# Another order of the ten chunks in a group: three for ScalarE first, then taking turns, three for VectorE last

## The chip, the cores and the metric

The kernel runs on one core of a Trainium2 chip. The metric is device time in microseconds for one execution; a median over several executions is given, and one more execution was recorded by the profiler.

## What is computed

39 embedding tables are looked up for 1024 samples (16 numbers each), which gives `X0` of 1024 x 39 x 16. Three layers of a compressed interaction network follow, then three dense layers. Cut to what matters:

```python
e = jnp.stack([tbl_0[ids[:, 0]], ..., tbl_38[ids[:, 38]]], axis=1)   # X0
for W, b in Ws:                                   # three layers, H = 128
    Xi = jnp.einsum('hjk,bjd,bkd->bhd', W.reshape(H, F0, Fi), X0, Xi) + b[None, :, None]
    res.append(Xi.sum(axis=2))
h = jnp.concatenate([jnp.concatenate(res, axis=1), dense_ctx], axis=1)
h = jnp.maximum(h @ W_top1 + b_top1, 0.0)
h = jnp.maximum(h @ W_top2 + b_top2, 0.0)
y = h @ W_top3
```

## The kernel before

The batch is cut into 8 tiles of 128 samples, a tile into 16 groups of 8 samples (8 samples x 16 numbers = 128 columns). Tiles 1 to 6 run in a loop of the hardware, tiles 0 and 7 are written out ahead of it and behind it. Each engine has its own program, with semaphores between them; the order on each engine is written out by hand.

The middle layer sets most of the work. For each group TensorE multiplies the layer's input with the weights of all 39 fields, in ten chunks of four fields (the last has three). A chunk is three matmul passes into one PSUM bank (L707), high and low parts of the operands. Five chunks, called A0 to A4 here (`("act", 0)` to `("act", 4)`), go to ScalarE, which scales each field's 128 columns by that field's value of X0, four activations a chunk (L430, `scale`). GpSimd sums the five scaled chunks in four adds (L368). The other five, D0 to D4, go to VectorE, which multiplies and adds them into `parts`, four instructions a chunk (three for D4; L583, `multiply_add`).

In the pass of group i, TensorE issues A0 to A4 of group i and D0 to D4 of group i-1, in the order of the list `ORDER`; c is the position in that list, 0 to 9. Other matmuls are hung on positions: the seven pairs of layer-0 matmuls for the next two groups (L698) at c = 4, 5, 6, 8, 9 of an even group and c = 0, 1 of an odd one (`L0_PLACES`); `g_matmul` of group i-2 (L731) at c = 4; transposes of X0 (L677) at c = 6 of groups 6 and 11; for the tile before, the last CIN layer at c = 0 to 3 of group 2 (L741, ten matmuls behind each of c = 0, 1, 2 and nine behind c = 3), and the dense layers at c = 4, 5, 6, 8 of group 3, c = 2, 3 of group 4 and c = 5 of group 5. What hangs on c comes behind the chunk that stands at c.

What makes a chunk wait on TensorE:

- A chunks take turns on two banks (`ACT_BANKS`), so each waits until the A chunk two before it has been scaled.
- D chunks use three banks in the order 0, 1, 2, 0, 1 (`DVE_BANK`). By `DVE_FREE`, D0 waits for the multiply-adds of D3 of the group before, D1 for its D4, D2 for its D2; D3 waits for D0 and D4 for D1 of the same group.
- A0 of an even group also waits for `x1_low` of VectorE.

VectorE's order in the pass of group i is: multiply-adds of D0; the two z products for layer 0 of group i+4 (L545 and L547, both operands in SBUF, as those of GpSimd's adds are); multiply-adds of D1; `x1_low` in odd groups; D2; a sum for the first result in odd groups; D3; D4; the sum `x2_sum` (L591). Multiply-adds of D0 wait for the four adds of GpSimd. In the last tile the products end with group 11.

ScalarE's order is A0, A1, `x1_high` in odd groups (L411), A2, A3, `g_copy` (L419), A4.

GpSimd's order is the four adds, behind A1, A2, A3 and A4. In groups 0 to 4 and 8 to 15 of tiles 0 to 6 it also issues a gather of one embedding table (L353) behind its first, second and fourth add, for the next tiles; groups 5, 6, 7 of those tiles and all of the last tile have no gathers. Its first add of a group waits for `x2_sum` of two groups before.

Of the kernel before, what the change touches and what calls it, by code (L numbers as in the profile page):

```python
# [50 lines left out]
FJ = F + 1  # L51
JC = 4
AC, DC = 5, 5
ORDER = [("act", 0), ("act", 1), ("dve", 0), ("act", 2), ("dve", 1),
         ("act", 3), ("dve", 2), ("act", 4), ("dve", 3), ("dve", 4)]
ACT_BANKS = 2
DVE_BANK = [0, 1, 2, 0, 1]
DVE_FREE = [-1, 0, -2, 1, 2]
# [47 lines left out]
def dlrm_cin_kernel(nc, tables, ids, dense_t, w0a, w0b, b0, w1_t, b1, w2_t, b2,  # L106
                    wt1, bt1, wt2, bt2, wt3, identity, spreads, row_mask, turned, out):
    ctx = ExitStack()
    with ctx:
# [549 lines left out]
        def _(pe):  # L659
# [114 lines left out]
            def body(t, first, last):  # L774
                for i in range(GPT):
                    before = (t, i - 1) if i > 0 else None if first else (t - 1, GPT - 1)
                    for c, (to, m) in enumerate(ORDER):

# [126 lines left out]
```

## Time and profile before

| | |
|---|---|
| median of 3 runs | 1426.35 us (1425.51 to 1426.58) |
| the profiled execution's own time | 1426.04 us |
| its span, first to last instruction | 1424.2 us |
| mean granted TensorE clock | 0.986 |
| TensorE busy | 1314.9 us, 92% |
| VectorE busy | 1095.7 us, 77% |
| GpSimd busy | 1019.1 us, 72% |
| ScalarE busy | 844.2 us, 59% |

Busy shares are means over the span; the first 70 us or so are loads and set-up. A row of the trace gives the start in us from the start of the span, how long it took, the engine, the line, the operation, the tile written and the tiles read, the shapes and the number of instructions merged into the row; in brackets stands the idle time of that engine ahead of it and what ended it. PE is TensorE's matmul, PEld its weight load, DVE is VectorE, ACT ScalarE, POOL GpSimd.

### The profile page before, as it was taken

Reading aid. Unit: us, or ns where it says so; the run is one execution under the profiler, and the core shown is the slowest. Engines: PE = TensorE matmul, PEld = TensorE weight load, DVE = VectorE, ACT = ScalarE, POOL = GpSimd, SP = SyncE. Lnnn points to the kernel's source line nnn. Section 1 sums busy time; section 2 is a strip of 40 time slices with the busy share of each in tenths; the row PEclk is TensorE's granted clock in tenths of the full one; section 3 lists DMA queues with packets and bytes.
Section 4 is the critical chain, followed back from the end, with each engine's and each line's share of the span. In section 5 each row is a group of like instructions: output and inputs, shape, how many; then the busy total and the mean of one; then the engine's idle time right before and its main releaser. Section 6 shows DMA issues by size and latency. Waiting matters only on the chain.

```text
span 1424.2 us, 26645 instructions
## 1 busy us (share of the span) xinstructions
PE 1314.9 (92%) x6200; PEld 1071.8 (75%) x6200; DVE 1095.7 (77%) x2978; ACT 844.2 (59%) x2833; POOL 1019.1 (72%) x852
## 2 busy tenths in 40 slices
PE   0359999999999999999989999999999999999997
PEld 0247787887878777887778878787778887788876
DVE  2129999689876989678886899769886788958982
ACT  1136676466655666566664666556665666656771
POOL 7689698668975598666986689755986669745660
PEclk9989999999999999999999999999999999999998
DMA  6121311013111121112210031111211122100000
GB/s 219 24 74 45 67 47 46 20 29 71 47 48 43 25 71 43 30 43 48 67 48 22 27 71 47 48 43 24 72 44 28 43 51 65 45 25 22 4 1 0
DMA packets 100438, 65.41 MB, mean 46 GB/s; under 512 B 70854, under 2 KB 77134, under 8 KB 99590
## 3 DMA queue, kind: packets, MB, share of 16 engines
q1 hardware_dynamic: 89513, 60.70, 16.1%
q0 software_dynamic: 10752, 2.77, 2.2%
q8 instruction: 64, 1.05, 0.3%
q14 instruction: 109, 0.89, 0.2%
HBM read 14.04 MB, written 2.24 MB: 11 GB/s over the span
## 4 chain that ended last, share of the span: by engine, by line
PE 75%; POOL 8%; issue 5%; DVE 5%; SPq 2%; DMA 2%; ACT 1%; DVEq 0%; POOLq 0%; ACTq 0%
PE y_act L707 26%; PE y_dve L707 24%; PE cin L698 12%; POOL emb L353 6%; PE misc L741 5%; PE g_ps L731 4%; DVE parts L583 3%; POOL parts L368 2%; DMA ids_tile<-in_ids 2%; SPq L292 2%; PE misc L752 2%; ACT scaled L430 1%; PE misc L762 1%; PE misc L754 1%; PE misc L677 1%
## 5 line engine op out<-in xcount | busy, mean ns | idle before, releaser
L430 ACT ACTIVATE scaled<-y_act,x_bd 128x128 f32<-128x128 f32 x2560 | 720.1, 373 | 477.5 <-PE y_act L707 435.2
L583 DVE SCALAR_TENSOR_TENSOR parts<-y_dve,x_bd,parts 128x128 f32<-128x128 f32 x2432 | 669.4, 341 | 226.5 <-PE y_dve L707 209.4
L368 POOL TENSOR_TENSOR parts<-parts,scaled 128x512 f32<-128x512 f32 x384 | 505.8, 1317 | 138.9 <-ACT scaled L430 126.7
L353 POOL DMA_INDIRECT emb<-in_tbl,ids_tile x336 | 348.4, 1037 | 72.7 <-issue 39.0
L707 PE MATMUL y_act<-w_hi,x_hi 128*128 128x512 f32 x640 | 326.8, 511 | 26.9 <-ACT scaled L430 13.8
L707 PE MATMUL y_dve<-w_hi,x_hi 128*128 128x512 f32 (+1 forms) x640 | 288.8, 451 | 13.2 <-DVE parts L583 12.8
L368 POOL TENSOR_TENSOR parts<-scaled 128x512 f32<-128x512 f32 x128 | 164.6, 1286 | 158.3 <-ACT scaled L430 117.0
L698 PE MATMUL cin<-z,w 117*128 117x256 f32 (+1 forms) x896 | 265.7, 378 | 0.4 <-DVE z L547 0.4
L707 PE MATMUL y_act<-w_lo,x_hi 128*128 128x512 f32 x640 | 255.2, 399 | 0.0
L707 PE MATMUL y_act<-w_hi,x_lo 128*128 128x512 f32 x640 | 254.7, 398 | 0.0
L707 PE MATMUL y_dve<-w_lo,x_hi 128*128 128x512 f32 (+1 forms) x640 | 247.5, 387 | 0.0
L707 PE MATMUL y_dve<-w_hi,x_lo 128*128 128x512 f32 (+1 forms) x640 | 245.9, 384 | 0.0
L698 PEld LDWEIGHTS cin<-z,w 117*128 117x128 f32 (+1 forms) x896 | 168.7, 189 | 34.2 <-issue 0.8
L591 DVE TENSOR_REDUCE x<-parts 128x128 f32<-128x640 f32 x128 | 166.5, 1301 | 12.3
L707 PEld LDWEIGHTS y_act<-w_hi,x_hi 128*128 128x128 f32 x640 | 120.9, 189 | 66.9 <-ACT scaled L430 26.5
L707 PEld LDWEIGHTS y_dve<-w_hi,x_hi 128*128 128x128 f32 x640 | 121.3, 190 | 52.1 <-DVE parts L583 26.5
L707 PEld LDWEIGHTS y_act<-w_hi,x_lo 128*128 128x128 f32 x640 | 121.4, 190 | 28.8
L545 DVE TENSOR_TENSOR z<-x_lay 117x512 f32<-117x512 f32 x128 | 134.7, 1052 | 5.8 <-issue 4.9
L707 PEld LDWEIGHTS y_act<-w_lo,x_hi 128*128 128x128 f32 x640 | 121.8, 190 | 22.9
L707 PEld LDWEIGHTS y_dve<-w_lo,x_hi 128*128 128x128 f32 x640 | 121.8, 190 | 22.6
L707 PEld LDWEIGHTS y_dve<-w_hi,x_lo 128*128 128x128 f32 x640 | 121.0, 189 | 23.2
L419 ACT COPY g_sb<-g_ps 128x320 f32<-128x320 f32 x128 | 96.3, 753 | 9.5 <-PE g_ps L731 9.5
(63 smaller groups left out, 693.4 us busy)
## 6 DMA issues: line engine op xcount, KB each, us to landing
x_lay<-x_f SPq DMA_DIRECT2D x558, 78.0 KB
emb<-in_tbl,ids_tile POOLq DMA_INDIRECT x336
x_diag<-x_bd SPq DMA_DIRECT2D x256, 9.8 KB
g_sb<-in_w_t SPq DMA_DIRECT2D x1, 2496.0 KB, 14.0
w<-in_w_t SPq DMA_DIRECT2D x1, 2496.0 KB, 19.9
turned<-emb SPq DMA_DIRECT2D x7, 312.0 KB, 5.3
x_f<-turned SPq DMA_DIRECT2D x7, 312.0 KB
x_f<-turned SPq DMA_DIRECT2D x7, 128.0 KB
```

The lines of the kernel that those rows point to most:

```text
L292: sp.dma_start(x_diag[rows, q % 2, :, b, 0:F], x_bd[rows, QG * q:QG * (q + 1), :]).then_inc(s_diag[q % 2], 16)
L353: nc.gpsimd.indirect_dma_start(out=emb[:, f * D:(f + 1) * D], out_offset=None, in_=tables[f], in_offset=bass.IndirectOffsetOnAxis(ap=ids_t ...
L368: nc.gpsimd.tensor_tensor(out_, a, b, ALU.add).then_inc(s_pool, 1)
L419: nc.scalar.copy(g_sb[:, :, GB * i:GB * i + GB].rearrange("k j b -> k b j"), g_ps[:, 0:GB * FJ].rearrange("k (b j) -> k b j", b=GB)).then_ ...
L430: ins = nc.scalar.activation(to[:, k * H:(k + 1) * H], y_act[(AC * i + m) % ACT_BANKS][:, k * H:(k + 1) * H], ACT.Copy, scale=x_bd[:, i, j ...
L545: nc.vector.tensor_tensor(to[:, 0:NB, :], lay[:, 0, :].unsqueeze(1).broadcast_to([KR, NB, P]), lay[:, NA:NA + NB, :], ALU.mult)
L583: nc.vector.scalar_tensor_tensor(out=acc, in0=bank[:, k * H:(k + 1) * H], scalar=x_bd[:, i, j:j + 1], in1=acc, op0=ALU.mult, op1=ALU.add). ...
L591: nc.vector.tensor_reduce(x2[:, i % 2, :], parts[:, first:first + JC + 1, :].rearrange("p s h -> p h s"), AX_X, ALU.add).then_inc(s_x2, 1)
L698: ins = nc.tensor.matmul(cin0, w0[0:rows, k, :], z[0:rows, pair % 2, k, :], start=(k == 0), stop=(k == KT - 1))
L707: ins = nc.tensor.matmul(bank[:, 0:hi - lo], x[:, i % 4 * P:(i % 4 + 1) * P], w[:, lo:hi], start=(p == 0), stop=(p == 2))
L731: nc.tensor.matmul(g_ps[:, 0:GB * FJ], x2[:, i % 2, :], x_diag[:, q % 2, i % QG, :, :], start=True, stop=True).then_inc(s_g, 1)
L741: ins = nc.tensor.matmul(misc[:, 0:P], w2[:, j, :], g_sb[:, j, :], start=(j == 0), stop=(j == F - 1))
```

## The change

The list `ORDER` is written in another order. A0 to A4 and D0 to D4 each keep their own order; D0 goes from behind A1 to behind A2, D1 from behind A2 to behind A3, D2 from behind A3 to behind A4. What hangs on c stays at the same c. Banks, waits and the programs of the other engines are not changed.

```diff
-ORDER = [("act", 0), ("act", 1), ("dve", 0), ("act", 2), ("dve", 1),
-         ("act", 3), ("dve", 2), ("act", 4), ("dve", 3), ("dve", 4)]
+ORDER = [("act", 0), ("act", 1), ("act", 2), ("dve", 0), ("act", 3),
+         ("dve", 1), ("act", 4), ("dve", 2), ("dve", 3), ("dve", 4)]
 ACT_BANKS = 2
 DVE_BANK = [0, 1, 2, 0, 1]
 DVE_FREE = [-1, 0, -2, 1, 2]
```

## Rows read from the trace of the kernel before

**Rows 1.** The page, part 1: busy us, share, instructions of each engine.

```profile
PE 1314.9 (92%) x6200; PEld 1071.8 (75%) x6200; DVE 1095.7 (77%) x2978; ACT 844.2 (59%) x2833; POOL 1019.1 (72%) x852
```

**Rows 2.** Busy by stretch, two groups: length; PE, PEld, DVE, ACT, POOL; clock; DMA.

```profile
1328.68:1346.57 17.89, 17.89 (x81) 14.56 (x79) 17.00 (x47) 12.69 (x43) 11.02 (x9) 1.00 0.04 6
```

**Rows 3.** Waits of TensorE's matmuls, whole span: total, times, longest.

```profile
PE y_act L707 <- ACT scaled L430: 13.8, 3, 11.6
...
PE y_dve L707 <- DVE parts L583: 12.8, 16, 2.3
```

**Rows 4.** Timeline of TensorE, last tile: an even group from 1319.21, an odd from 1328.68.

```profile
1319.21 0.39 PE L707 MATMUL y_act<-w_hi,x_hi 128*128 128x512 f32 x1
...
1319.91 0.40 PE L707 MATMUL y_act<-w_hi,x_hi 128*128 128x512 f32 x1
...
1320.62 0.40 PE L707 MATMUL y_dve<-w_hi,x_hi 128*128 128x512 f32 x1
...
1321.35 0.19 PEld L707 LDWEIGHTS y_act<-w_hi,x_hi 128*128 128x128 f32 x1 [0.30 <-ACT scaled L430]
...
1327.72 0.53 PE L707 MATMUL y_dve<-w_hi,x_hi 128*128 128x384 f32 x1
...
1328.68 0.58 PE L707 MATMUL y_act<-w_hi,x_hi 128*128 128x512 f32 x1
...
1330.93 0.58 PE L707 MATMUL y_dve<-w_hi,x_hi 128*128 128x512 f32 x1
...
1331.82 0.39 PE L707 MATMUL y_act<-w_hi,x_hi 128*128 128x512 f32 x1
...
1336.58 0.34 PE L707 MATMUL y_dve<-w_hi,x_hi 128*128 128x384 f32 x1
```

**Rows 5.** Timeline of ScalarE in the same two groups.

```profile
1320.16 3.34 ACT L430 ACTIVATE scaled<-y_act,x_bd 128x128 f32<-128x128 f32 x12 [0.68 <-issue]
...
1329.76 2.27 ACT L430 ACTIVATE scaled<-y_act,x_bd 128x128 f32<-128x128 f32 x8 [1.65 <-PE y_act L707]
1331.90 0.49 ACT L411 ACTIVATE x_hi<-cin,b_sb 128x256 fp32r<-128x256 f32 x1
```

**Rows 6.** Groups by line, TensorE: the last CIN layer; busy us, mean ns.

```profile
L741 PE MATMUL misc<-g_sb,w 128*128 128x128 f32 x624 | 77.1, 281 | 0.8 <-ACT g_sb L419 0.8
```

**Rows 7.** Timeline of VectorE and GpSimd in the same two groups.

```profile
1322.61 1.28 POOL L368 TENSOR_TENSOR parts<-scaled 128x512 f32<-128x512 f32 x1 [1.76 <-DVE x L591]
...
1323.48 0.95 DVE L545 TENSOR_TENSOR z<-x_lay 117x512 f32<-117x512 f32 x1
...
1324.03 1.54 POOL L368 TENSOR_TENSOR parts<-parts,scaled 128x512 f32<-128x512 f32 x1
1324.36 1.64 DVE L547 TENSOR_TENSOR z<-x_lay 117x384 f32<-117x384 f32 x1
...
1332.01 1.13 DVE L583 SCALAR_TENSOR_TENSOR parts<-y_dve,x_bd,parts 128x128 f32<-128x128 f32 x4 [0.82 <-PE y_dve L707]
...
1333.06 0.94 DVE L545 TENSOR_TENSOR z<-x_lay 117x512 f32<-117x512 f32 x1
```

**Rows 8.** Timeline of GpSimd and VectorE in a group with gathers, tile 3.

```profile
681.43 1.23 POOL L353 DMA_INDIRECT emb<-in_tbl,ids_tile  x1 [0.16 <-issue]
...
681.76 0.55 DVE L547 TENSOR_TENSOR z<-x_lay 117x384 f32<-117x384 f32 x1
...
682.69 1.30 POOL L368 TENSOR_TENSOR parts<-parts,scaled 128x512 f32<-128x512 f32 x1
```

**Rows 9.** Timeline of TensorE: two waits at the borders of tiles.

```profile
237.66 0.50 PE L707 MATMUL y_dve<-w_hi,x_hi 128*128 128x512 f32 x1 [1.76 <-DVE parts L583]
...
400.79 0.61 PE L707 MATMUL y_act<-w_hi,x_hi 128*128 128x512 f32 x1 [2.04 <-issue]
```

**Rows 10.** Busy time by stretch behind those waits; columns as in rows 2.

```profile
401.00:404.80 3.80, 3.80 (x10) 2.70 (x10) 2.72 (x7) 1.49 (x6) 1.39 (x2) 0.55 0.41 109
239.00:240.00 1.00, 1.00 (x6) 0.82 (x5) 1.00 (x3) 0.56 (x3) 0.01 (x1) 1.00 0.49 133
```

## The prediction

> **What bounds the kernel now.** I read the busy shares first: TensorE 92% of the span, VectorE 77%, GpSimd 72%, ScalarE 59% [rows 1]. An average over stages says little, so next the busy time by stretch: in one odd group and the even one after it in the last tile, 17.89 us, TensorE is busy for all 17.89, VectorE for 17.00 [rows 2]. The waits agree: in the whole span TensorE's matmuls of the y chunks waited 12.8 us for VectorE and 13.8 for ScalarE [rows 3]; 11.6 of the latter is one wait early in tile 0. So TensorE sets the pace, with almost no gaps, and VectorE is one microsecond per pair of groups behind it. A gap that the new order puts into TensorE's stream is paid in full; a delay on VectorE is paid once it is longer than its slack.
>
> Names: A0 to A4 are ScalarE's chunks of group i, D0 to D4 VectorE's of group i-1. All offsets count from the start of the group's A0.
>
> **What the change does, part by part.** No instruction is added or removed. D0 goes behind A2, D1 behind A3, D2 behind A4. Layer 0 steps, g_matmul, layer 2 and the top layers keep their numbers c, so they stay between the same slots; SP's DMA orders aren't touched.
>
> *Step 1, A2 in even groups.* ScalarE has two banks, so A2 waits until A0 is scaled. The timeline of an even group shows when that is: A0 starts at 1319.21, its scaling at 1320.16, 0.95 later [rows 4, 5]; a run of twelve activations takes 3.34 us, so four take 1.11 [rows 5], A0 is scaled by 2.06, and A2's weight load starts at 1321.35, put down to ScalarE [rows 4]. That is 2.14 after A0. A2 already waits there today, with D0 in front of it (1320.62, offset 1.41) [rows 4]. In the new order nothing lies between A1 and A2: A2 still starts at 2.14, and D0, one chunk of 0.70 (A1 to D0: 1319.91 to 1320.62), comes behind it. The group gets 0.70 us longer. Nothing hides it: what filled the gap was D0 itself.
>
> How often: tiles have eight even groups. In group 2 of tiles 1 to 7 ten layer-2 matmuls stand behind A0 and again behind A1; at 77.1/624 = 0.124 us each [rows 6] that is 1.24 us twice, more than the gap, so nothing is lost there. Group 0 of tile 0 has no D chunks and doesn't change. That leaves 7 per tile, 56, and group 15 of the last tile, which has no layer 0: 57. 57 x 0.70 = 39.9 us. Bounds: 0.62 (if the weight load waits 0.08 less) to 0.80 (a first pass that couldn't load its weights ahead): 35 to 46.
>
> *Step 2, A2 in odd groups.* Here a layer-0 pair follows A0 and another A1, so the third chunk stands at 2.25 (1328.68 to 1330.93) [rows 4]. A0's scaling starts at 1.08 and ends at about 2.22 [rows 5]: A2 is ready within 0.05 of its slot. I take nothing; the bound is 0.1 us in 64 groups, 6 us. D0 moves to A2's old slot, 3.14 (1331.82) [rows 4], 0.89 later than now.
>
> *Step 3, what D0's delay does to VectorE in odd groups.* Today VectorE begins D0's multiply-adds at 3.33 (1332.01) and the first z product at 4.38 (1333.06) [rows 7]. D4 needs the bank of D1, so it waits for D1's multiply-adds, which stand behind both products; its slot is at 7.90 (1336.58) [rows 4]. With D0 at 3.14, the multiply-adds start some 0.97 later at 4.1 and the first product at 5.15.
>
> What a product costs depends on GpSimd. In the even group of the last tile the first product, asked for at 1323.48 while GpSimd's add ran from 1322.61 to 1323.89, ended at 1324.43; GpSimd's next add, waiting from 1324.03, took 1.54 to 1325.57; the second product, asked for at 1324.36, took 1.64, to 1326.00 [rows 7]. The two engines took turns, each waiting for the other's whole instruction. A free second product takes 0.55 [rows 8]; a product released from a wait ends some 0.45 to 0.55 after it.
>
> Now place GpSimd in a new odd group without gathers. ScalarE ends A1 at 3.35 and runs x1_high from 3.22, for 0.49 [rows 5]; A2, which now stands at 2.25 instead of 3.14, is scaled right behind, from about 3.62 to 4.76. GpSimd, whose first add of 1.28 follows A1 and is over by 4.8, starts the second at some 4.85, to 6.13. The product of 5.15 falls into it, ends at 6.68; the third add (A3, now at 3.84, is scaled some 2.1 later) takes its turn, 6.68 to 7.97; the second product ends at 8.40, D1's multiply-adds (1.12, as D0's in [rows 7]) at 9.42. D4, due at 7.90, starts at 9.47: 1.57 us late, and 0.10 for weights not loaded ahead: 1.67 us. Behind D4 on TensorE stands the next even group's A0, so all of it is late. The order of the first collision hangs on 0.3 us (4.85 against 5.15); if the product comes first, only the second waits, D1 is done at 8.5, and the loss is 0.75.
>
> How often: groups without gathers are 5, 6, 7 in tiles 0 to 6 and all of tile 7. Odd ones with products and no top-layer matmuls ahead of D4: 14 and 5 (1, 5, 7, 9, 11), 19. 19 x 1.67 = 31.7 us; bounds 0 and 19 x 2.0 = 38. In even groups D4 lies at 9.21 in the new order (its old 8.51, 1327.72 [rows 4], plus 0.70); today's turns end the second product at 6.79 and so D1 at 7.9, at most 0.9 later at 8.8: no wait.
>
> *Step 4, groups with gathers.* GpSimd issues a gather behind its first add: from the gather's start to the next add are 1.26 us (681.43 to 682.69) [rows 8], so its second add starts near 6.2 and both products (5.15 to 6.22) are through before it: a product beside a gather took 0.55 [rows 8]. D1 is done at 7.35, before 7.90: nothing. Bound: if GpSimd's phase lay 0.4 us elsewhere, up to 1.1 us in 35 groups, 38 us. What D chunks wait for VectorE today, 12.8 us [rows 3], should shrink, as a D0 that comes 0.9 to 1.5 us later in its group finds its bank free, and a pair longer by 0.7 gives VectorE time to catch up; part of it lies in the start and the end, which don't change. I take back half, 6; bounds 0 and 12.8.
>
> **Rivals.**
> 1. *Only A2's wait is paid.* GpSimd and the products miss each other in odd groups as well (a phase 0.3 us other than my offsets, then 0.75 or nothing): 1426 + 40 - 6 = 1460 without collisions, 1474 with the weak one. For it: the phase is narrow. Against: the even groups of today show the full pattern. Chance 0.29.
> 2. *Collisions with gathers too.* The phase in the 13 gather groups slips, 1.1 us in some or all of 35 groups: 1492 + 20 to 38 = 1512 to 1530. Against: the 0.4 us between the second product and the second add. Chance 0.09.
> 3. *The clock falls.* If each of the 19 waits of 1.67 cost what the one of 2.04 did (3.8 us at 0.55 [rows 10], so 0.45 x 3.8 = 1.7 lost) it would be 1492 + 32 = 1524. Against: the 1.76 us wait that cost none [rows 9, 10]. The page of the clock paragraph would have it so. Chance 0.06.
> 4. *Not slower.* ScalarE's work arrives earlier in odd groups (A2 by 0.89), so GpSimd's sums come earlier, and the waits for VectorE of [rows 3] go: 1426 - 12.8 = 1413 at most. It decides only if A2 costs nothing in even groups, that is if A0 were scaled by 1.41 after its start; the trace has it at 2.1. Or the change does nothing, if VectorE and not TensorE were the bound; then TensorE would show gaps, and it shows none. Chance 0.06 together, half of it within 0.2%.
>
> **How the numbers follow.** Forecast 0.50, rivals as above. The likeliest is 1492. Its own range, 35 to 46, 25 to 38 and 0 to -12, is some 1478 to 1508. The range has to take in most of rival 1 (from 1456) and the lower end of rival 2: 1456 to 1510, which leaves out about 0.17. 0.2% of 1426 is 2.9 us, about what a measurement tells from no change. Slower 0.94, same 0.03, faster 0.03.
>
> **What would show it.** In the profile after: TensorE's matmuls of y_act waiting for ScalarE in 57 groups, each A2's weight load some 2.14 after A0; D0 right behind. In the last tile and in groups 5 and 7 of the others, D4 of odd groups waiting some 1.6 for VectorE, the two products together taking 3.2 us there instead of 1.4; a pair near 20.3 us against 17.89, and near 18.6 where gathers run. Wrong would be: an A2 that starts at 1.41 in even groups, products that stay short in odd groups, waits for VectorE in gather groups, a granted clock under 1.00 outside the tile boundaries.

## The result and the profile after

The changed kernel takes 1515.45 us (median of 4 runs, 1514.18 to 1516.11) against 1426.18 us before on the same chip: ratio 1.0623, 95% interval 1.0607 to 1.0638, slower by 89 us. That is the forecast direction and 5 us above the range. The profiled execution took 1515.21 us, its span is 1513.4, its mean granted clock 0.988.

The waits of TensorE's matmuls over the whole span (total us, times, longest), which answer to [rows 3]:

```profile
PE y_dve L707 <- DVE parts L583: 45.8, 49, 1.8
PE y_act L707 <- ACT scaled L430: 36.3, 54, 5.0
PE y_act L707 <- issue: 19.3, 6, 3.8
```

Waits for VectorE went from 12.8 to 45.8 us. Those for ScalarE went from three, 13.8 us with one of 11.6 among them, to 54: 53 of 0.5 to 0.6 us, 52 of them in even groups, and one of 5.0 in tile 0. These idle times start at the modelled end of the matmul ahead, so each is 0.1 to 0.3 us shorter than what the stream of matmuls loses. Where the time went is therefore read better from the length of the groups, from one A0 to the next, over all 8 tiles of both traces:

| groups | how many | before, us | after, us | sum of the differences |
|---|---|---|---|---|
| even, but group 2 | 55 | mostly 9.49 | 10.2 | 32.9 |
| 2, and 3 but in tile 7 | 15 | 18.03, 13.51 (tile 0: 10.20, 8.41) | 18.03, 13.51 (tile 0: 10.14, 8.42) | 0.0 |
| odd without gathers (3 and 13 of tile 7 don't change) | 21 | 8.42 (5: 9.14) | 10.04 (5: 10.08) | 24.7 |
| odd with gathers, 1, 9, 11, 13 | 27 | 8.42 (9: 8.76, 11: 9.22) | 9.37 (1: 9.99) | 21.2 |
| 15 of tiles 0 to 6 | 7 | 8.42, at a loop border 10.6 to 11.4 | 9.37, 12.9 to 13.4 | 12.9 |
| start and end | | | | -2.4 |

The sum is 89.3 (of rounded numbers), the difference of the spans 1513.4 - 1424.2 = 89.2.

One odd group and the even one after it in the last tile took 17.89 us before [rows 2]. After, TensorE is busy 18.27 of 20.16 (columns as there), and the granted clock stays at 1.00, the 2.4 GHz level, with a wait in each of the two groups:

```profile
1414.04:1434.20 20.16, 18.27 (x79) 14.42 (x78) 18.73 (x47) 12.81 (x43) 10.96 (x9) 1.00 0.03 6
```

TensorE's timeline there, an even group from 1403.84 and an odd one from 1414.04, which answers to [rows 4]:

```profile
1403.84 0.39 PE L707 MATMUL y_act<-w_hi,x_hi 128*128 128x512 f32 x1
...
1404.53 0.40 PE L707 MATMUL y_act<-w_hi,x_hi 128*128 128x512 f32 x1
...
1405.98 0.19 PEld L707 LDWEIGHTS y_act<-w_hi,x_hi 128*128 128x128 f32 x1 [1.02 <-ACT scaled L430]
...
1406.79 0.40 PE L707 MATMUL y_dve<-w_hi,x_hi 128*128 128x512 f32 x1
...
1414.04 0.58 PE L707 MATMUL y_act<-w_hi,x_hi 128*128 128x512 f32 x1
...
1417.17 0.39 PE L707 MATMUL y_dve<-w_hi,x_hi 128*128 128x512 f32 x1
...
1423.45 0.44 PE L707 MATMUL y_dve<-w_hi,x_hi 128*128 128x384 f32 x1 [1.36 <-DVE parts L583]
```

In the even group A2's weight load stands 2.14 after A0, to the hundredth where it stood before [rows 4], and D0 behind it at 2.95 instead of 1.41. In the odd group D0 is at 3.13, as forecast, and D4 at 9.41 instead of 7.90. VectorE and GpSimd in the same odd group, answering to [rows 7]:

```profile
1417.52 1.29 POOL L368 TENSOR_TENSOR parts<-scaled 128x512 f32<-128x512 f32 x1 [3.44 <-ACT scaled L430]
1418.96 4.53 POOL L368 TENSOR_TENSOR parts<-parts,scaled 128x512 f32<-128x512 f32 x3
...
1418.08 1.13 DVE L583 SCALAR_TENSOR_TENSOR parts<-y_dve,x_bd,parts 128x128 f32<-128x128 f32 x4 [1.36 <-PE y_dve L707]
1419.12 1.68 DVE L545 TENSOR_TENSOR z<-x_lay 117x512 f32<-117x512 f32 x1
1420.72 1.64 DVE L547 TENSOR_TENSOR z<-x_lay 117x384 f32<-117x384 f32 x1
1422.29 1.11 DVE L583 SCALAR_TENSOR_TENSOR parts<-y_dve,x_bd,parts 128x128 f32<-128x128 f32 x4
```

Both products wait for an add: 1.68 and 1.64 us, 3.2 together as forecast, and D1's multiply-adds end at 1423.40, 0.05 us ahead of D4. Three adds take 4.53 us instead of some 3.9: GpSimd waits in between.

In a group with gathers (tile 3, A0 at 744.17), which answers to [rows 8]:

```profile
749.12 0.96 POOL L353 DMA_INDIRECT emb<-in_tbl,ids_tile  x1 [0.15 <-ACT scaled L430]
749.36 0.68 DVE L545 TENSOR_TENSOR z<-x_lay 117x512 f32<-117x512 f32 x1
749.96 1.86 DVE L547 TENSOR_TENSOR z<-x_lay 117x384 f32<-117x384 f32 x1
750.10 1.30 POOL L368 TENSOR_TENSOR parts<-parts,scaled 128x512 f32<-128x512 f32 x1
751.75 1.11 DVE L583 SCALAR_TENSOR_TENSOR parts<-y_dve,x_bd,parts 128x128 f32<-128x128 f32 x4
752.92 0.19 PEld L707 LDWEIGHTS y_dve<-w_hi,x_hi 128*128 128x128 f32 x1 [1.12 <-DVE parts L583]
```

The first product is free (0.68). The second, asked for at 749.96, ends at 751.82, behind the add of 750.10 to 751.40, and D4 starts at 8.75 instead of 7.90. The forecast had nothing here.

### The profile page after: what moved, and what is told of

It is laid out like the page before. It is cut to its first block, busy times and chain, and to the rows that moved or that the text cites. A ratio compares the mean times of both kernels' runs of the same rounds, so it can differ in the third digit from the quotient of the medians.

```text
span 1513.4 us, 26645 instructions
## 1 busy us (share of the span) xinstructions
PE 1343.3 (89%) x6200; PEld 1069.6 (71%) x6200; DVE 1155.3 (76%) x2978; ACT 849.4 (56%) x2833; POOL 1017.8 (67%) x852
## 4 chain that ended last, share of the span: by engine, by line
PE 76%; DVE 8%; issue 7%; POOL 5%; ACT 3%; DVEq 0%; DMA 0%; ACTq 0%; POOLq 0%
PE y_act L707 26%; PE y_dve L707 24%; PE cin L698 12%; DVE parts L583 5%; PE misc L741 5%; POOL emb L353 4%; PE g_ps L731 4%; ACT scaled L430 3%; DVE z L547 2%; PE misc L752 1%; DVE z L545 1%; PE misc L762 1%; PE misc L754 1%; POOL parts L368 1%; PE misc L677 1%
## 5 line engine op out<-in xcount | busy, mean ns | idle before, releaser
L707 PE MATMUL y_act<-w_hi,x_hi 128*128 128x512 f32 x640 | 311.7, 487 | 55.8 <-ACT scaled L430 36.3
L707 PE MATMUL y_dve<-w_hi,x_hi 128*128 128x512 f32 (+1 forms) x640 | 307.9, 481 | 45.8 <-DVE parts L583 45.8
L547 DVE TENSOR_TENSOR z<-x_lay 117x384 f32<-117x384 f32 x128 | 152.8, 1194 | 0.0
L545 DVE TENSOR_TENSOR z<-x_lay 117x512 f32<-117x512 f32 x128 | 139.2, 1087 | 1.7 <-ACT x_lay L234 1.6
```

What stands on the lines that cost most here:

```text
L545: nc.vector.tensor_tensor(to[:, 0:NB, :], lay[:, 0, :].unsqueeze(1).broadcast_to([KR, NB, P]), lay[:, NA:NA + NB, :], ALU.mult)
L547: nc.vector.tensor_tensor(to[:, NB:KT, :], lay[:, 1, :].unsqueeze(1).broadcast_to([KR, KT - NB, P]), lay[:, NA:NA + KT - NB, :], ALU.mult) ...
L707: ins = nc.tensor.matmul(bank[:, 0:hi - lo], x[:, i % 4 * P:(i % 4 + 1) * P], w[:, lo:hi], start=(p == 0), stop=(p == 2))
```

## The experiments

In all of them the ratio is to the kernel before, run on the same chip.

**Only the front of the change, A2 ahead of D0.**

```diff
-A0 A1 D0 A2 D1 A3 D2 A4 D3 D4
+A0 A1 A2 D0 D1 A3 D2 A4 D3 D4
```

> Of the change only the front part: A2 goes ahead of D0, the rest of the list is as before (A0 A1 A2 D0 D1 A3 D2 A4 D3 D4). Theory (A2's wait in even groups, plus D4 waiting in odd groups because VectorE's products take turns with GpSimd's adds): A2 costs 0.70 in 57 groups, 40 us; in odd groups D0 is as late as in the change, so the first product still meets GpSimd's second add, but A3 and with it the third add come about 1 us later than in the change, so the second product is free: D4 waits some 0.35 instead of 1.62 us in odd groups without gathers, and as in the change (0.95) in those with. Sum 1490 to 1505. Rival 1 (D4 waits because D0 is late, whatever GpSimd does): as the change, 1515. Rival 2 (only A2's wait counts, D4's comes from the rest of the list): 1466.

Measured: 1495.04 us, ratio 1.0493 (1.0466 to 1.0519), within 1490 to 1505. VectorE in an odd group of the last tile:

```profile
1379.31 1.66 DVE L544 TENSOR_TENSOR z<-x_lay 117x512 f32<-117x512 f32 x1
1380.89 0.55 DVE L546 TENSOR_TENSOR z<-x_lay 117x384 f32<-117x384 f32 x1
```

Only the first product waits. Odd groups without gathers take 8.93 us instead of 8.42 (group 5 stays at 9.14), most with gathers 9.37, even ones 10.2: this one move holds most of the loss, and D4's wait depends on when the third add comes, at the same lateness of D0.

**Only the end, D2 behind A4.**

```diff
-A0 A1 D0 A2 D1 A3 D2 A4 D3 D4
+A0 A1 D0 A2 D1 A3 A4 D2 D3 D4
```

> Of the change only the end: D2 goes behind A4, three D chunks last, the rest of the list is as before (A0 A1 D0 A2 D1 A3 A4 D2 D3 D4). Theory: D0, D1 and the products stay where they were, A4 waits for A2 which is long scaled, so nothing is lost: 1422 to 1432. Rival (three chunks in a row for VectorE are what D4 waits for): D4 waits in odd groups, 1440 or more.

Measured: 1428.13 us, ratio 1.0029 (1.0016 to 1.0041). Three D chunks in a row cost next to nothing; even groups are 0.15 us longer (9.64), for which no cause was sought.

**A quarter of each add, new order and old order.** GpSimd adds 128 of 512 columns; three quarters of the sum are left out. An add then takes 0.49 us on the mean instead of 1.31. Not shown in the edit: both kernels also set the columns that are left out to zero, once, ahead of the loop.

```diff
-nc.gpsimd.tensor_tensor(out_, a, b, ALU.add).then_inc(s_pool, 1)
+nc.gpsimd.tensor_tensor(out_[:, 0:H], a[:, 0:H], b[:, 0:H], ALU.add).then_inc(s_pool, 1)
```

> The changed order, and GpSimd adds only the first 128 of each 512 columns (three quarters of the sum are left out), so that each add holds the two engines' common way to SBUF for about a quarter of its time. Theory: the products hardly wait, D4's waits in odd groups go (about 56 us of the 89), A2's wait in even groups stays: 1450 to 1465, and 35 to 45 more than the old order with the same small adds. Rival (D4 waits because D0 is late, whatever GpSimd does): 1500 or more, and 80 to 90 more than the old order with small adds.

> The order of before with the same small adds of GpSimd (three quarters of the sum are left out): the control of the run with the new order. Theory: TensorE's few waits for VectorE go, 1412 to 1424. Rival: no change, 1426.

Measured: new order 1453.04 us, ratio 1.0199 (1.0175 to 1.0222); old order 1407.50, ratio 0.9876 (0.9852 to 0.9899), which is 5 us below its expected stretch. The difference between the two orders is 45.5 us instead of 89. TensorE's waits in the new order with small adds:

```profile
PE y_act L709 <- ACT scaled L430: 36.9, 55, 5.6
...
PE y_dve L709 <- DVE parts L583: 1.2, 1, 1.2
```

49 waits for VectorE became one, those for ScalarE stay. Odd groups away from a border are 8.42 us again (11, with its transposes, 9.25; 3 and 5, with dense layers, as before), even ones without other work 10.2. D0 still starts 3.14 us after A0. So D0's lateness alone makes D4 wait nowhere; it does so through the adds. And the two parts of the loss are separate: some 45 us stay without any D4 wait.

**Two gathers behind the first add, new order and old order.** The second add comes a gather later. Not shown in the edit: the lines that issue the gathers were changed as well, so that two can stand at one place.

```diff
-GATHER_PLACES = [1, 2, 4]
+GATHER_PLACES = [1, 1, 4]
```

> The changed order, and GpSimd issues both of its first two gathers behind its first add (first, first, fourth instead of first, second, fourth), so in a group with gathers its second add comes about 1 us later, some 6.9 after A0. Theory (in groups with gathers the second product is asked for just ahead of the second add and loses to it): both products are through before the add, D4 does not wait, odd groups of that kind fall from 9.37 to about 8.42 us: 1475 to 1492. Rival 1 (D4 waits there for another reason, D0 late or VectorE full): 1510 or more. Rival 2 (the gather itself stops the products): with two gathers in a row the products wait longer, 1515 or more.

> The control: the order of before with both gathers behind the first add. Theory: TensorE hardly waits there today, so the time stays within some 5 us, 1420 to 1430. Rival: GpSimd's later adds make VectorE late, 1435 or more.

Measured: new order 1480.48 us, ratio 1.0398 (1.0367 to 1.0429); old order 1427.18, ratio 1.0016 (1.0002 to 1.0031). GpSimd and VectorE in an odd group with gathers, new order:

```profile
732.56 0.95 POOL L353 DMA_INDIRECT emb<-in_tbl,ids_tile  x1 [0.15 <-ACT scaled L430]
733.82 0.96 POOL L353 DMA_INDIRECT emb<-in_tbl,ids_tile  x1 [0.30 <-ACT scaled L430]
734.78 1.31 POOL L368 TENSOR_TENSOR parts<-parts,scaled 128x512 f32<-128x512 f32 x1
...
732.80 0.68 DVE L545 TENSOR_TENSOR z<-x_lay 117x512 f32<-117x512 f32 x1
733.40 0.55 DVE L547 TENSOR_TENSOR z<-x_lay 117x384 f32<-117x384 f32 x1
```

The products stand where they stood against the first gather in the changed kernel (0.24 and 0.84 behind its start), and both are free, since a gather and not an add comes next. Odd groups 1, 9 and 13 fall to 8.44, group 11 to 9.25; groups 5 and 7 and the last tile, without gathers, stay at 10.05. So in the groups with gathers D4 waits because the second product waits for an add. Of the 35 us that this edit takes off the changed kernel, some 28 are these waits; the rest lies at the loop borders.

**Layer 0 between A0, A1 and A2 in even groups, new order.**

```diff
-L0_PLACES = [(0, 4), (0, 5), (0, 6), (0, 8), (0, 9), (1, 0), (1, 1)]
+L0_PLACES = [(0, 0), (0, 1), (0, 6), (0, 8), (0, 9), (1, 0), (1, 1)]
```

> The changed order, and in even groups two pairs of layer-0 matmuls move from behind c = 4 and 5 to behind c = 0 and 1, between A0, A1 and A2, as they stand in odd groups. Theory (A2 in even groups waits for A0's scaling and the wait is paid in full): A2's slot goes to 2.25, its wait ends, 0.70 in 57 groups, 40 us back; D0 then is as late in even groups as in odd ones and D4 stands nearer, so up to 0.3 us a group of new waits: 1475 to 1492. Rival (VectorE or GpSimd and not A2's wait sets the length of even groups): 1508 or more.

Measured: 1507.17 us, ratio 1.0576 (1.0550 to 1.0602): 15 us above the expected stretch; it gave back only some 6 us. Even groups went from 10.2 to 9.94, not to 9.5. TensorE has a new kind of wait:

```profile
PE cin L698 <- DVE res L558: 19.9, 48, 1.8
```

One such place in the timeline, a first layer-0 pair on TensorE, and VectorE's sum that it waits for:

```profile
688.66 0.67 PE L698 MATMUL cin<-z,w 117*128 117x256 f32 x2 [0.36 <-DVE res L558]
...
688.10 0.41 DVE L558 TENSOR_REDUCE res<-cin 128x16 f32<-128x256 f32 x1
```

A2's wait was replaced: layer 0 needs `res0_sum` out of its bank, and VectorE, held up in the odd group, had it done only at 688.51, 1.08 us after the even group's A0 (687.43).

**Both edits together, new order.**

> The changed order with both edits: two gathers behind GpSimd's first add, and layer-0 pairs behind c = 0 and 1 of even groups. Theory (with layer 0 moved, A2's wait was gone, but VectorE, late by D4's waits in the odd groups, held the first layer-0 pair of the even group instead, 9.94 us; with D4's waits gone in groups with gathers nothing holds it): even groups with gathers fall from 9.94 to some 9.5, odd ones to 8.42, against 10.21 and 8.44 with the gathers alone: 1450 to 1465. Rival (even groups are held by something else and stay near 9.94): 1467 to 1475.

Measured: 1456.07 us, ratio 1.0229 (1.0197 to 1.0261), as expected. Where no D4 wait delays VectorE, even groups fall to 9.37 to 9.58; behind the odd groups without gathers they stay at 9.94. So the miss of the run before was D4's lateness handed on.

**A0 scaled by one instruction, new order.** The three other fields of A0 get the first one's factor.

```diff
+if m == 0:
+    nc.scalar.activation(to[:, :], y_act[(AC * i + m) % ACT_BANKS][:, :], ACT.Copy,
+                         scale=x_bd[:, i, 0:1]).then_inc(s_scaled, 1)
+    return
```

> The changed order; ScalarE scales A0 with one instruction of 512 columns by the first field's value (the other three fields of A0 get the wrong factor), so A0 is scaled about 0.5 us earlier. Theory (A2 in even groups waits for A0's scaling): A2 starts 0.45 to 0.55 us earlier in 57 groups, even groups fall from 10.21 to about 9.7, odd ones stay: 1483 to 1493. Rival (A2's wait is covered by VectorE): 1508 or more.

Measured: 1495.90 us, ratio 1.0487 (1.0461 to 1.0514), 3 us above the expected stretch. The one instruction takes 0.69 us on the mean instead of 1.11 for four, so A0 is scaled 0.42 earlier and not 0.5. D0 behind A2 comes 0.42 earlier (at 2.53 after A0, tile 3, group 12), and even groups fall by 0.36, to 9.85: A2's start moves with A0's scaling.

**One layer-0 pair between A1 and D0 in even groups, old order.**

```diff
-L0_PLACES = [(0, 4), (0, 5), (0, 6), (0, 8), (0, 9), (1, 0), (1, 1)]
+L0_PLACES = [(0, 1), (0, 5), (0, 6), (0, 8), (0, 9), (1, 0), (1, 1)]
```

> The order of before, and in even groups one pair of layer-0 matmuls moves from behind c = 4 to behind c = 1, between A1 and D0. Theory: A2 in the old order waits some 0.05 us for A0's scaling in even groups and loads its weights late, 0.12 in all; the pair puts 0.43 us ahead of it, the wait goes: 57 x 0.12 = 7 us less than before, 1416 to 1421. Rival (the small wait is covered elsewhere): no change, 1422 to 1428.

Measured: 1415.93 us, ratio 0.9937 (0.9917 to 0.9957), at the lower end of the expected stretch and 8 us less than before. TensorE in an even group of the last tile (A0, A1, layer 0, D0, A2):

```profile
1309.86 0.39 PE L707 MATMUL y_act<-w_hi,x_hi 128*128 128x512 f32 x1
...
1310.55 0.40 PE L707 MATMUL y_act<-w_hi,x_hi 128*128 128x512 f32 x1
...
1311.26 0.60 PE L698 MATMUL cin<-z,w 117*128 117x256 f32 x2
1311.50 0.58 PE L707 MATMUL y_dve<-w_hi,x_hi 128*128 128x512 f32 x1
...
1312.38 0.39 PE L707 MATMUL y_act<-w_hi,x_hi 128*128 128x512 f32 x1
```

A2 now stands at 2.52, its weights are loaded ahead, and even groups take 9.32 us instead of 9.49. So A2 was a little late already in the old order, and work put ahead of it there gains time, where the change took work away from that place and lost.

## Why the prediction was wrong

Against the forecast sum of 65.6 us the even groups came out 1.0 lower, step 3 came out 7.0 lower, step 4 27.9 higher; the loop borders, which had no term, added 6.2, and start and end took off 2.4.

*Step 1, A2 in even groups:* the mechanism was right. A2's weight load stands 2.1 to 2.2 us after A0, and most even groups lose 0.70 to 0.75 (group 0 of the loop's tiles is another matter, as told with the clock below). Group 4 loses 0.86, as a dense layer stood ahead of its A2 before. In group 10 of tiles 1 to 6 the difference is 0.0, since its D0 waited 0.6 for VectorE before, and that wait is gone. With such waits gone, all even groups lose 32.9 us, against 39.9 less 6 taken back. With small adds, where TensorE hardly waits for VectorE in either order, the same 55 groups lose 39.1. So both terms were close, but the 6 was a guess (half of 12.8), and its size came out by luck. That A2's wait for A0's scaling is the cause rests on the run with A0 scaled sooner and on the one with layer 0 ahead of A2 in the old order; with layer 0 there in the new order, another wait took its place.

*Step 2, A2 in odd groups:* right, no loss (odd groups of 8.42 us with small adds).

*Step 3, odd groups without gathers:* the mechanism was right, 1.63 us a group against 1.67, but the term was mis-sized, 24.7 against 31.7 us. In most tiles group 5 loses 0.94 and not 1.67, as the last dense layer (c = 5) stands ahead of its D4 and takes 0.73 of the wait; the forecast had left out only group 3 for that reason. And the first collision was a close call, with some luck in it: in the last tile the second add's row begins 0.16 us ahead of the first product's (1418.96 against 1419.12), not 0.30. In group 5 of tile 1 GpSimd's first add starts 0.22 later than in tile 2 (3.81 after A0 against 3.59), and the weaker case of the forecast came:

```profile
310.51 1.29 POOL L368 TENSOR_TENSOR parts<-scaled 128x512 f32<-128x512 f32 x1 [2.89 <-ACT scaled L430]
311.88 3.40 POOL L368 TENSOR_TENSOR parts<-parts,scaled 128x512 f32<-128x512 f32 x2
...
311.90 0.68 DVE L545 TENSOR_TENSOR z<-x_lay 117x512 f32<-117x512 f32 x1
312.50 1.64 DVE L547 TENSOR_TENSOR z<-x_lay 117x384 f32<-117x384 f32 x1
```

Only the second product waits, D1's multiply-adds are done 8.47 us after A0, and the group, with the dense layer ahead of D4, is only 0.02 us longer than before.

*Step 4, groups with gathers:* this is the step that failed: it charged nothing, and these groups lose some 28 us. "Both products ... are through before it" was wrong for the second one. By the forecast's own figures that product would end at 6.22, with the add near 6.2, so there was no margin. Two things were wrong in it. The 1.26 us from gather to add of [rows 8] came from a gather that started while a product ran (in the kernel before, 78 such gathers take 1.23 us at the median, all others 0.95 to 0.96), so the second add came at 5.93 and not 6.2. And the second product, asked for 0.14 us ahead of the add's row, lost its turn all the same and waited 1.3. D4's wait then costs 0.95 us in groups 9 (0.6 more than before), 13 and 15, 0.15 in 11, where transposes stand ahead of D4, and 1.55 in group 1, where the first product loses already:

```profile
615.06 0.95 POOL L353 DMA_INDIRECT emb<-in_tbl,ids_tile  x1
616.03 1.31 POOL L368 TENSOR_TENSOR parts<-parts,scaled 128x512 f32<-128x512 f32 x1
...
615.41 2.49 DVE L545 TENSOR_TENSOR z<-x_lay 117x512 f32<-117x512 f32 x1
```

Together some 28 us: 21.2 in groups 1, 9, 11, 13 and 0.95 in each group 15. That is the second rival, to which the forecast gave a chance of 0.09; its bound of 38 us for these groups did not enter the range. (The stretches that it did add up, 35 to 46, 25 to 38 and 0 to -12, give 1474 to 1510 and not 1478 to 1508.) The run with two gathers shows the cause by taking the waits away.

*The borders of the loop*, which no step named, lost 6.2 us more (waits put down to "issue", 19.3 us against 13.1). In all twelve kernels traced the next tile's A0 starts 3.7 to 4.7 us after D1's multiply-adds end, while it starts 2.5 to 4.6 after D4 itself. D4's is the last wait of the loop's body, so this reads as if the jump begins when that wait is over; a later D1 then shows as a longer border. No run tests it by itself.

## What to carry to other kernels

Where an engine keeps two banks, the third chunk in a row waits for the whole evacuation of the first; count that wait from a row, and ask what fills it, since moving the filler behind it costs the filler's length each time. When work is moved on an engine that is full, follow it to the engines behind: 0.9 us of delay cost 1.6, because it put a product into the way of an add. Take a duration for a bound from an instruction that nothing delayed, and don't call a margin of a few tenths of a microsecond safe.

## What the runs showed of the hardware

VectorE's products (two operands in SBUF) and GpSimd's adds take turns, whole instruction by whole instruction. The Trainium skill, page "SBUF — State Buffer", section "Who interferes with whom", says that a VectorE instruction with two inputs in SBUF contends with a GpSimd instruction that reads SBUF, and that the order of issue decides who blocks. The last tile agrees (1.68 and 1.64 us for products that take 0.68 and 0.55 alone).

The order in which the rows begin is not that order. In groups with gathers, products that start 0.64 to 0.93 us after a gather, with an add behind it, run after that add although its row begins later (749.96 against 750.10; in group 1 even 615.41 against 616.03). With a second gather behind instead of the add, one that starts 0.84 after the first is free (733.40, 0.55). So in these groups an add that is ready behind a gather has its claim before its row begins; since when, the rows don't show. In group 5 of tile 1, without gathers, the product went first though the add's row begins 0.02 us earlier (311.88 against 311.90).

A gather that starts while a product runs takes 1.23 us at the median in both orders, any other 0.95 to 0.97.
